# Second expert layer: sorted rows that carry the residual and are scattered straight into the output

## The chip, the cores and the metric

The kernel runs on one core of a Trainium2 chip (trn2). Times are device microseconds (us) of one execution; lower is better. A time given as a median is that of several runs without a look inside; the profile is one further execution, recorded instruction by instruction.

## The reference, cut to what matters

The input has 4096 tokens (8 sequences of 512) of 128 float32 numbers. Two layers follow one another. Each adds to the running sum `x` an attention and an expert layer, both of the layer-normed `x`. The first layer's two attentions and its 32 experts (four per token) are not touched by the change. In the second layer one attention (no softmax, a Laplacian function instead) and 8 experts work, of which each token takes the one with the highest router logit:

```python
normed = _layernorm(hidden_states, ln_w, ln_b)
xf = normed.reshape(-1, h)
logits = xf @ router_w
top_idx = jnp.argmax(logits, axis=-1)
top_score = jax.nn.sigmoid(jnp.max(logits, axis=-1))
def body(acc, ew):                      # once for each of the 8 experts
    g, u, d, e = ew
    w = jnp.where(top_idx == e, top_score, 0.0)[:, None]
    xe = xf * w
    hmid = jax.nn.silu(xe @ g) * (xe @ u)
    return (acc + hmid @ d, None)
...
x = x + _L1_attn_ref(xn, ...) + _L1_ffn_ref(xn, ...)
```

The kernel computes an expert only for the tokens that chose it, so the tokens have to be sorted by expert and their results put back in the order of the tokens.

## The kernel before, in words

Five instruction streams, one for each engine, are written by hand, and they meet in semaphores. VectorE is called DVE, ScalarE ACT, GpSimd POOL, TensorE PE; SyncE (SP) issues most DMAs. An engine executes its stream in order, so an instruction that waits holds up all that stand behind it.

The stages follow one another: the attentions of the first layer, its experts on sorted rows, then the second layer in 8 rounds of 512 tokens (four tiles of 128), then the experts of the second layer on sorted rows, and the end.

**Second layer.** For each engine, `LAYER1` lists the steps of one round with a place in time; `layer1_steps` repeats the list every `PERIOD1 = 27` units and sorts all steps, so up to three rounds overlap. In a round POOL issues 16 `gather` steps (L691: rows of the first layer's expert results `ys0`, 128 rows each, into `yg`), and 4 `scatter` steps (L698). DVE adds the gathered rows to the round's residual `acc_all[:, r]` (`adds` L1607 the first 12 gathers, `stats` L1610 the last 4), norms the sum, and the attention and the shared expert follow. `top1` finds each token's expert, `rank` its place among the sorted rows (`slots1`). ACT's `xes` writes the scaled, normed token into `xes`; DVE puts the token's number behind it. A row in `xes` has `ROW1 = P + 4` = 132 numbers (528 bytes). POOL's `scatter` writes four tiles of such rows by `slots1` into `xs1` in DRAM. Steps 26.7 to 37 of a round are the places of its scatters, and gathers of a round r stand at 27r - 32.3 to 27r - 7.1, so scatters of one round stand among the gathers of the next but one. `fin` (L1706, step 47.1 on DVE) adds the attention and the shared expert to `acc_all[:, r]`; that is the last step of a round.

**Tables.** When all 8 rounds are through, PE and DVE turn the count of rows of each expert into tables in three turns (`expert_tables`): where its unused tail begins (`tail1_i`), and for each of 40 tiles the expert and the first row. SP then writes zeros behind the rows of each expert (`zero_tails`, L503) and waits for them.

**Sorted experts.** 40 tiles of 128 sorted rows, four in a group, 10 groups. SP loads a group (`load_rows1`, L561) into one of three buffers `zin1`. PE transposes it, multiplies it with the weights of its expert, ACT and DVE form the gated product, PE transposes that and multiplies by the third weight, and DVE copies the result to `y1_tm` (L1741). POOL scatters each tile by its tokens' numbers into `ys1` in DRAM (L705); rows that only fill a tile up go to a place behind the tokens (`apart1`, L1718 and L1720). When all have landed, SP loads `ys1` back, now in the order of the tokens (`yk`, L575), DVE adds each round to `acc_all` (L1744), and SP stores the sum to `out` (L579).

Of the kernel before, what the change touches and what calls it, by code (L numbers as in the profile page):

```python
# [12 lines left out]
I32 = mybir.dt.int32  # L13
# [37 lines left out]
ROW1 = P + 4  # L51
# [7 lines left out]
def attention_steps(rounds):  # L59
# [48 lines left out]
    for g in range(GROUPS * rounds):  # L108
# [8 lines left out]
        for t in range(TT):  # L117
# [20 lines left out]
            + tuple(("scatter", at) for at in (26.7, 30.6, 33.1, 37)),  # L138
}


def layer1_steps(engine, rounds):

    got = []
    for r in range(rounds):
        seen = {}
        for what, at in LAYER1[engine]:
            seen[what] = seen.get(what, -1) + 1
            got.append((PERIOD1 * r + at, (what, r, seen[what])))
    return [step for at, step in sorted(got)]  # L150
# [7 lines left out]
def build(nc, io, out):  # L158
# [9 lines left out]
    MISC1 = order_of(order1["PE"], ("xfT", "router", "rank"))  # L168
# [5 lines left out]
    ys1 = nc.dram_tensor("ys1", (TOKENS + TILES1 * P, P), F32, kind="Internal").ap()  # L174
    ctx = ExitStack()
    with ctx:
# [63 lines left out]
        ids_first = sb("ids_first", [P, TT, ROW1 - P], I32)  # L240
# [8 lines left out]
         mask1, base1, sc1, cvec, zin1, xinT1, sg1, hm1, hmT1, y1_tm, ends1, past1, width1, expert1_i,  # L249
         place1_i, tail1_i, count1, slots1, choice1, slot1f, tokens1, apart1, yg, biasl, w_l1, rows1,  # L250
         _, prep_t, prep_e, onehot, relc, shift, _, yk) = region(
# [30 lines left out]
             ("zin1", [P, 3, 4, ROW1], F32), ("xinT1", [P, 2, T], F32), ("sg1", [P, 4, 2 * P], F32),  # L282
             ("hm1", [P, 2, 4, 2 * P], F32), ("hmT1", [P, 2, 2 * T], F32), ("y1_tm", [P, 2, 4, P], F32),
# [4 lines left out]
             ("slots1", [P, TT], I32), ("choice1", [P, TT], F32), ("slot1f", [P, TT], F32), ("tokens1", [P, TILES1], I32), ("apart1", [P, 4], F32),  # L288
# [3 lines left out]
            [("home_place", [P, LAP_PLACE], F32), ("yk", [P, rounds, TT, P], F32)])  # L292
# [58 lines left out]
        table_pe = sem("table_pe")  # L351
# [36 lines left out]
        scattered1 = sem("scattered1")  # L388
# [10 lines left out]
        zin1_full = [sem(f"zin1_full{i}") for i in range(3)]  # L399
# [10 lines left out]
        gathered1 = [sem(f"gathered1_{i}") for i in range(rounds)]  # L410
        out_ready = sem("out_ready")
        out_stored = sem("out_stored")
# [56 lines left out]
        def _(sp):  # L469
# [86 lines left out]
            def load_rows1(s):  # L556
                places = nc.values_load_multi_w_load_instructions(
                    place1_i[0:1, 4 * s:4 * s + 4], [SP_ENGINE], min_val=0, max_val=CAP * E1,
                    skip_runtime_bounds_check_because="the row is cut off at the tile of zeros")[1]
                for j in range(4):  # L560
                    sp.dma_start(zin1[:, s % 3, j, :], xs1[bass.ds(places[j], P), :]).then_inc(zin1_full[s % 3], 16)  # L561
# [12 lines left out]
            for r in range(rounds):  # L574
                sp.dma_start(yk[:, r, :, :], ys1[T * r:T * (r + 1), :].rearrange("(t p) c -> p t c", p=P))\  # L575
                    .then_inc(gathered1[r], 16)
            for r in range(rounds):
                sp.wait_ge(out_ready, r + 1)
                sp.dma_start(out[r].rearrange("(t p) c -> p t c", p=P), acc_all[:, r, :, :]).then_inc(out_stored, 16)  # L579
            sp.wait_ge(out_stored, rounds * 16)  # L580

        @block.gpsimd
        def _(pool):
# [12 lines left out]
            pool.iota(ids_first[:, :, :], [[P, TT], [0, ROW1 - P]], base=0, channel_multiplier=1)  # L596
# [111 lines left out]

        @block.scalar
        def _(act):  # L710
# [109 lines left out]
            for what, r, n in order1["ACT"]:  # L820
# [33 lines left out]
                elif what == "xes":  # L854
                    act.wait_ge(score_ready, r + 1)
                    act.wait_ge(side2_full, SIDE2["xeT", r, 0] + 1)
                    if r:
                        act.wait_ge(scattered1, r * TT * 16)
                    for t in range(TT):
                        ins = act.activation(xes[:, t, 0:P], pair[:, 1, t * P:(t + 1) * P], ACT.Copy, scale=sc1[:, t:t + 1])  # L860
# [53 lines left out]
        def _(pe):  # L914
# [229 lines left out]
            for what, r, n in order1["PE"]:  # L1144
# [50 lines left out]
                elif what == "rank":  # L1195
# [5 lines left out]
                              start=False, stop=True).then_inc(misc1_full, 1)  # L1201
                elif what in ("up0", "up1"):
# [38 lines left out]
            for n in range(3):  # L1241
                expert_tables(E1, TILES1, cums1[:, TT, :], width1, past1, n).then_inc(table_pe, 1)
                pe.wait_ge(table_dve, 4 + n)
            of_group1 = {}
            for s in range(SORT1 + 3):
                if s < SORT1:
                    pe.wait_ge(zin1_full[s % 3], 64 * (s // 3 + 1))
                    if s >= 1:
                        pe.wait_ge(xinT1_ready, s)
                    for j in range(4):  # L1250
                        ins = pe.transpose(ring1[:, 0, j * P:(j + 1) * P], zin1[:, s % 3, j, 0:P], ident[:, :])
                    ins.then_inc(xinT1_full, 1)
# [37 lines left out]
        def _(dve):  # L1290
# [310 lines left out]
            for what, r, n in order1["DVE"]:  # L1601
# [55 lines left out]
                elif what == "rank":  # L1657
# [6 lines left out]
                    if r:  # L1664
                        dve.wait_ge(scattered1, r * TT * 16)
                    dve.tensor_scalar(xes[:, :, P:ROW1].bitcast(I32), ids_first[:, :, :], float(T * r), None, ALU.add)
                    dve.tensor_copy(slots1[:, :], slot1f[:, :]).then_inc(rows1_ready, 1)
# [41 lines left out]
            for n in range(3):  # L1709
                dve.wait_ge(table_pe, n + 1)  # L1710
                expert_tables(E1, TILES1, 2 * P, tail1_i, count1, ends1, width1, past1, expert1_i, place1_i, n)
            for s in range(SORT1 + 3):
                if s < SORT1:
                    dve.wait_ge(xinT1_full, s + 1)
                    if s >= 2:
                        dve.wait_ge(gu_full, 4 * (s - 1))
                    ids = zin1[:, s % 3, :, P].bitcast(I32)
# [85 lines left out]
```

## Time and profile before

| | us |
|---|---|
| median of 3 runs | 2173.02 (2172.45 to 2176.05) |
| the profiled execution's own time | 2178.49 |
| its span, first to last instruction | 2176.7 |
| PE busy | 1895.7 (87%) |
| DVE busy | 1353.0 (62%) |
| ACT busy | 1127.2 (52%) |
| POOL busy | 939.6 (43%) |

The shares are means over stages with different limits. The second layer runs from about 1809 to 2066 us, the sorted experts from 2074 to 2160, the end from there. An instruction that issues a DMA on POOL counts as busy while POOL writes the transfer's descriptors; on SP it does not count.

### The profile page before, as it was taken

To read this page: it belongs to the slowest core of one execution; us is meant where nothing else is said; L and a number is where in the kernel's file an instruction comes from. 1 tells how busy PE (TensorE), PEld (TensorE's weight loads), DVE (VectorE), ACT (ScalarE), POOL (GpSimd) and SP (SyncE) were. 2 spreads that over 40 slices of the span, in tenths; PEclk is the share of its full clock that TensorE was granted. 3 is DMA by queue.
4 is the path that set the end of the run, shared out by engine and by line. 5 is a ranking of instruction groups with operands and counts; after the bars stand their busy time and mean duration, and the time that the engine had idled before them with its cause. 6 is when DMAs were issued, how large, how long until landed. Compare 5 with 4: busy or idle time off the path is not lost.

```text
span 2176.7 us, 29137 instructions
## 1 busy us (share of the span) xinstructions
PE 1895.7 (87%) x9518; PEld 1248.9 (57%) x9518; DVE 1353.0 (62%) x2827; ACT 1127.2 (52%) x1956; POOL 939.6 (43%) x1115
## 2 busy tenths in 40 slices
PE   4999899999989998999899999989996794777584
PEld 2665576556656655665566556656663783444353
DVE  5556756675676567656855675666644345888643
ACT  1454555555555555554555555555555342888721
POOL 4332445254433544352535154433623346777224
PEclk9999999999999999999999999999998796888787
DMA  1000000000000000000000000000022772111033
GB/s 47 1 1 6 1 7 12 8 3 11 8 6 3 11 13 1 6 12 9 1 8 12 7 3 11 8 0 4 10 67 77 212 204 81 48 48 47 16 79 108
DMA packets 89711, 66.11 MB, mean 30 GB/s; under 512 B 11405, under 2 KB 81818, under 8 KB 89562
## 3 DMA queue, kind: packets, MB, share of 16 engines
q1 hardware_dynamic: 71866, 39.11, 6.4%
q0 software_dynamic: 10496, 21.58, 3.3%
q10 hardware_dynamic: 7200, 3.54, 0.6%
q8 instruction: 79, 1.29, 0.3%
q14 instruction: 70, 0.57, 0.1%
HBM read 35.67 MB, written 28.53 MB: 29 GB/s over the span
## 4 chain that ended last, share of the span: by engine, by line
PE 62%; DVE 15%; POOL 9%; issue 6%; SPq 4%; ACT 2%; DMA 2%; POOLq 0%; DVEq 0%; ACTq 0%
PE ring L1011 10%; PE acc L1051 10%; PE ring L1034 8%; PE ring L1038 5%; PE ring L1039 5%; PE ring L1040 5%; POOL yg L691 5%; DVE negmax L1478 4%; PE ring L1014 3%; DVE rot_a L1469 2%; DVE rot_b L1470 2%; PE misc L949 2%; SPq L518 2%; POOL xs L698 1%; PE misc L956 1%
## 5 line engine op out<-in xcount | busy, mean ns | idle before, releaser
L1478 DVE TENSOR_REDUCE negmax<-ring 128x1 f32<-128x512 f32 x1024 | 693.6, 687 | 444.9 <-PE ring L1011 250.1
L752 ACT ACTIVATE probs<-ring 128x512 f32<-128x512 f32 x1024 | 604.0, 597 | 609.9 <-PE ring L1040 408.7
L1011 PE MATMUL ring<-kmask,qrep 96*128 96x512 f32 x1024 | 456.0, 445 | 74.0 <-DVE negmax L1478 72.3
L1034 PE MATMUL ring<-qrep,kmask 128*128 128x512 f32 x1024 | 417.5, 408 | 10.5 <-ACT probs L752 8.8
L1011 PEld LDWEIGHTS ring<-kmask,qrep 96*128 96x128 f32 x1024 | 194.0, 189 | 284.8 <-DVE negmax L1478 156.0
L594 POOL TENSOR_TENSOR pool_spare<-neghalf 128x1 f32<-128x1 f32 x64 | 12.4, 194 | 585.4 <-ACT krep L745 583.1
L640 POOL TENSOR_TENSOR rot_a<-rot_a,rot_b 128x512 f32<-128x512 f32 x128 | 163.7, 1279 | 211.5 <-DVE rot_b L1470 211.0
L1051 PE MATMUL acc<-probs,vext 128*9 128x512 f32 x2048 | 250.6, 608 | 0.0
L1034 PEld LDWEIGHTS ring<-qrep,kmask 128*128 128x128 f32 x1024 | 195.6, 191 | 66.7 <-ACT qrep L761 14.8
L645 POOL TENSOR_TENSOR u_lo<-rot_a,u_hi 128x512 fp32r<-128x512 f32 x128 | 165.7, 1294 | 99.0 <-ACT u_hi L757 99.0
L1014 PE MATMUL ring<-pos_hi,u_hi 128*128 128x512 f32 x512 | 203.9, 398 | 0.0
L1038 PE MATMUL ring<-u_hi,pos_hi 128*128 128x512 f32 x512 | 203.0, 396 | 0.0
L1039 PE MATMUL ring<-u_hi,pos_lo 128*128 128x512 f32 x512 | 202.5, 396 | 0.0
L1040 PE MATMUL ring<-u_lo,pos_hi 128*128 128x512 f32 x512 | 201.4, 393 | 0.0
L634 POOL TENSOR_SCALAR kmask<-krep,headmask 128x512 fp32r<-128x512 f32 x256 | 173.2, 693 | 0.0
L691 POOL DMA_INDIRECT yg<-ys,slots x128 | 134.6, 1052 | 46.7 <-issue 38.4
L663 POOL DMA_INDIRECT xs<-xk,slots x128 | 128.1, 1000 | 48.7 <-issue 29.4
L757 ACT ACTIVATE u_hi<-rot_a 128x512 fp32r<-128x512 f32 x128 | 80.6, 629 | 103.7 <-POOL rot_a L640 103.7
L1051 PEld LDWEIGHTS acc<-probs,vext 128*9 128x9 f32 x2048 | 43.9, 90 | 130.4 <-issue 113.1
L1040 PEld LDWEIGHTS ring<-u_lo,pos_hi 128*128 128x128 f32 x512 | 96.2, 188 | 23.8
L1039 PEld LDWEIGHTS ring<-u_hi,pos_lo 128*128 128x128 f32 x512 | 96.1, 188 | 22.5
L1038 PEld LDWEIGHTS ring<-u_hi,pos_hi 128*128 128x128 f32 x512 | 97.0, 190 | 20.6
(307 smaller groups left out, 2763.8 us busy)
## 6 DMA issues: line engine op xcount, KB each, us to landing
ys<-y_tm SPq DMA_DIRECT2D x40, 256.0 KB, 2.6
zin<-xs SPq DMA_DIRECT2D x120, 64.0 KB, 2.1
zin<-xs SPq DMA_DIRECT2D x40, 66.0 KB, 1.9
zin<-xs ACTq DMA_DIRECT2D x40, 64.0 KB, 2.4
xs<-zeros SPq DMA_DIRECT2D x33, 64.0 KB, 1.6
x_in<-in_x SPq DMA_DIRECT2D x8, 256.0 KB, 2.8
xs<-xk,slots POOLq DMA_INDIRECT x128, 2.3
yg<-ys,slots POOLq DMA_INDIRECT x128, 2.6
```

Of the source, the lines that this page charges most:

```text
L634: ins = pool.tensor_scalar(kmask[:, HG * (g % 3) + h, :], krep[:, :], headmask[:, h:h + 1], 1.0, ALU.mult, ALU.mult)
L645: pool.tensor_tensor(u_lo[:, u_of(g), n, :], rot_a[:, k % 2, :], u_hi[:, u_of(g), n, :].bitcast(F32), ALU.subtract).then_inc(ulo_ready, 1)
L691: pool.indirect_dma_start(yg[:, b, k, t, :], None, ys0, bass.IndirectOffsetOnAxis(slots0[:, r, c:c + 1], 0),).then_inc(gathered[b][k // 3] ...
L752: act.activation(probs[:, i % NPROB, :], ring2[:, i % 2, :], ACT.Exp, scale=float(HD) ** -0.5).then_inc(ring2_free, 1)
L1011: ins = pe.matmul(ring1[:, r % 2, :], qrep[0:96, g % 3, t * P:(t + 1) * P], kmask[0:96, HG * (g % 3) + h, :], start=True, stop=not rel(g))
L1014: ins = pe.matmul(ring1[:, r % 2, :], u_hi[:, u_of(g), h, t * P:(t + 1) * P], pos_hi[:, :], start=False, stop=True)
L1034: ins = pe.matmul(ring2[:, r % 2, :], kmask[:, HG * (g % 3) + h, at_keys], qrep[:, g % 3, :], start=True, stop=not rel(g))
L1038: pe.matmul(ring2[:, r % 2, :], pos_hi[:, at_keys], u_hi[:, u, h, :], start=False, stop=False)
L1039: pe.matmul(ring2[:, r % 2, :], pos_lo[:, at_keys], u_hi[:, u, h, :], start=False, stop=False)
L1040: ins = pe.matmul(ring2[:, r % 2, :], pos_hi[:, at_keys], u_lo[:, u, h, :], start=False, stop=True)
L1051: ins = pe.matmul(acc[32 * h:32 * h + HD + 1, :], vext[:, KIND[g], n, HG * HEADS_OF[g] + h, :], probs[:, (g * 16 + HG * n + h) % NPROB, :] ...
L1478: dve.tensor_reduce(negmax[:, g % 2, t, h:h + 1], ring1[:, r % 2, :], AX.X, ALU.max, negate=True).then_inc(ring1_free, 1)
```

## The change: what it does

- A sorted row grows to `ROW1 = HEAD1 + P` = 260 numbers (1040 bytes): the scaled token, the token's number, and behind them the residual. `fin` writes its sum into the row in `xes` instead of `acc_all`; `xes` and `slots1` are doubled.
- POOL's scatters of a round move from steps 26.7 to 37 to steps 50 to 54.5, and wait for `fin` of their round. Step 50 of a round r stands behind all gathers of round r + 2 and the first two of round r + 3.
- The three turns of the tables become steps of the last round on PE and DVE.
- The loads of sorted rows have six buffers instead of three, and a buffer is free when its group's result is written.
- DVE adds the row's residual to the expert's result as it takes it out of PSUM. POOL scatters the sum into `out`; a row whose number is beyond the last token is left out by a bound on the index (`bounds_check`). The two instructions for such rows become one copy.
- `ys1`, the load of `yk`, the eight additions and the eight stores at the end go.

```diff
-ROW1 = P + 4
+HEAD1 = P + 4
+ROW1 = HEAD1 + P
+NZIN1 = 6
...
-            + tuple(("scatter", at) for at in (26.7, 30.6, 33.1, 37)),
+            + tuple(("scatter", at) for at in (50, 51.5, 53, 54.5)),
...
+TABLES1 = {"PE": (28.6, 29.6, 31), "DVE": (28.8, 29.8, 31.2)}
...
+        if r == rounds - 1:
+            for n, at in enumerate(TABLES1.get(engine, ())):
+                got.append((PERIOD1 * r + at, ("table", r, n)))
...
-             ("xes", [P, TT, ROW1], F32), ("lg", [P, TT, E1], F32), ("m81", [P, TT, 8], F32), ("i81", [P, TT, 8], U32),
+             ("xes", [P, 2, TT, ROW1], F32), ("lg", [P, TT, E1], F32), ("m81", [P, TT, 8], F32), ("i81", [P, TT, 8], U32),
...
             zero_tails(E1, tail1_i, xs1, ROW1, 2 + E0 + E1, 2)
-            sp.wait_ge(scattered1, rounds * TT * 16)
+            for b in range(2):
+                sp.wait_ge(scattered1[b], rounds // 2 * TT * 16)
             sp.wait_ge(table_dve, 6)
-            for s in range(3):
+            for s in range(NZIN1):
                 load_rows1(s)
-            for s in range(SORT1 - 3):
-                sp.wait_ge(xinT1_full, s + 1)
-                sp.wait_ge(xinT1_ready, s + 1)
-                load_rows1(s + 3)
+            for s in range(SORT1 - NZIN1):
+                sp.wait_ge(y1_ready, s + 1)
+                load_rows1(s + NZIN1)
             for i in range(2):
                 sp.wait_ge(y1_stored[i], 64 * len(range(i, SORT1, 2)))
-            for r in range(rounds):
-                sp.dma_start(yk[:, r, :, :], ys1[T * r:T * (r + 1), :].rearrange("(t p) c -> p t c", p=P))\
-                    .then_inc(gathered1[r], 16)
-            for r in range(rounds):
-                sp.wait_ge(out_ready, r + 1)
-                sp.dma_start(out[r].rearrange("(t p) c -> p t c", p=P), acc_all[:, r, :, :]).then_inc(out_stored, 16)
-            sp.wait_ge(out_stored, rounds * 16)
...
                         pool.wait_ge(xes_ready, r + 1)
+                        pool.wait_ge(fin_free, r + 1)
                     pool.indirect_dma_start(
-                        xs1, bass.IndirectOffsetOnAxis(slots1[:, n:n + 1], 0), xes[:, n, :], None,
-                        ).then_inc(scattered1, 16)
+                        xs1, bass.IndirectOffsetOnAxis(slots1[:, r % 2, n:n + 1], 0), xes[:, r % 2, n, :], None,
+                        ).then_inc(scattered1[r % 2], 16)
...
-                        ys1, bass.IndirectOffsetOnAxis(tokens1[:, 4 * g + j:4 * g + j + 1], 0), y1_tm[:, g % 2, j, :], None,
-                        ).then_inc(y1_stored[g % 2], 16)
+                        out.rearrange("b t c -> (b t) c"), bass.IndirectOffsetOnAxis(tokens1[:, 4 * g + j:4 * g + j + 1], 0),
+                        y1_tm[:, g % 2, j, :], None, bounds_check=TOKENS - 1, oob_is_err=False).then_inc(y1_stored[g % 2], 16)
...
-                    if r:
-                        act.wait_ge(scattered1, r * TT * 16)
+                    if r >= 2:
+                        act.wait_ge(scattered1[r % 2], r // 2 * TT * 16)
...
+                elif what == "table":
+                    pe.wait_ge(table_dve, 3 + n)
+                    pe.wait_ge(misc1_free, MISC1[what, r, n])
+                    expert_tables(E1, TILES1, cums1[:, TT, :], width1, past1, n).then_inc(misc1_full, 1)
...
             pe.wait_ge(fin_free, rounds)
-            for n in range(3):
-                expert_tables(E1, TILES1, cums1[:, TT, :], width1, past1, n).then_inc(table_pe, 1)
-                pe.wait_ge(table_dve, 4 + n)
...
-                    if r:
-                        dve.wait_ge(scattered1, r * TT * 16)
+                    if r >= 2:
+                        dve.wait_ge(scattered1[b], r // 2 * TT * 16)
...
+                elif what == "table":
+                    dve.wait_ge(misc1_full, MISC1[what, r, n] + 1)
+                    expert_tables(E1, TILES1, 2 * P, tail1_i, count1, ends1, width1, past1, expert1_i, place1_i, n)
+                    dve.wait_ge(table_dve, 4 + n)
+                    dve.tensor_copy(spare[:, :], neghalf[:, 0:1]).then_inc(misc1_free, 1)
...
-                    dve.tensor_tensor(acc_all[:, r, :, :], acc_all[:, r, :, :], tiles(pair[:, 1, :]), ALU.add)\
+                    dve.tensor_tensor(xes[:, b, :, HEAD1:ROW1], acc_all[:, r, :, :], tiles(pair[:, 1, :]), ALU.add)\
                         .then_inc(fin_free, 1)
...
-                    after(dve.scalar_tensor_tensor(apart1[:, :], ids, float(TOKENS), tiles_f[:, 4 * s:4 * s + 4],
-                                                   ALU.is_ge, ALU.mult))
-                    dve.tensor_tensor(tokens1[:, 4 * s:4 * s + 4], ids, apart1[:, :], ALU.add)
+                    dve.tensor_copy(tokens1[:, 4 * s:4 * s + 4], zin1[:, s % NZIN1, :, P].bitcast(I32))
...
-                    dve.tensor_copy(flat(y1_tm[:, g % 2, :, :]), ring1[:, 1, :]).then_inc(y1_ready, 1)
-            for r in range(rounds):
-                dve.wait_ge(gathered1[r], 16)
-                dve.tensor_tensor(acc_all[:, r, :, :], acc_all[:, r, :, :], yk[:, r, :, :], ALU.add)\
-                    .then_inc(out_ready, 1)
+                    dve.tensor_tensor(y1_tm[:, g % 2, :, :], tiles(ring1[:, 1, :]), zin1[:, g % NZIN1, :, HEAD1:ROW1], ALU.add)\
+                        .then_inc(y1_ready, 1)
```

## Rows read from the trace of the kernel before

**Rows 1.** The page's first line: span and instructions.

```profile
span 2176.7 us, 29137 instructions
```

**Rows 2.** The end of the chain of waits: start us, us, what.

```profile
2142.59 0.70 DVE y_tm L1741
...
2143.56 0.95 POOL ys L705
...
2157.44 2.24 DMA ys<-y_tm,tokens
...
2170.43 0.69 DVE acc_all L1744
```

**Rows 3.** Busy time (instructions) in two stretches: PE, PEld, DVE, ACT, POOL; clock, DMA.

```profile
1900.00:1950.00 50.00, 37.84 (x143) 22.42 (x141) 42.45 (x127) 43.78 (x56) 38.85 (x37) 0.83 0.18 48
...
2100.00:2150.00 50.00, 47.52 (x279) 34.50 (x277) 24.53 (x46) 11.85 (x22) 30.32 (x33) 1.00 0.20 59
```

**Rows 4.** POOL's instructions in time: start us, us, line [idle before].

```profile
1809.08 1.01 POOL L691 DMA_INDIRECT yg<-ys,slots  x1 [7.99 <-DMA ys<-y_tm]
...
1856.28 1.00 POOL L698 DMA_INDIRECT xs<-xes,slots  x1 [0.30 <-issue]
...
1999.07 2.26 POOL L698 DMA_INDIRECT xs<-xes,slots  x1 [0.30 <-issue]
...
2017.15 1.24 POOL L691 DMA_INDIRECT yg<-ys,slots  x1 [0.30 <-issue]
...
2045.23 0.95 POOL L698 DMA_INDIRECT xs<-xes,slots  x1 [0.31 <-issue]
```

**Rows 5.** DVE's waits from 1880 to 2018 us: total, times, longest.

```profile
DVE acc_all L1607 <- DMA yg<-ys,slots: 9.7, 4, 3.5
...
DVE acc_all L1610 <- DMA yg<-ys,slots: 3.0, 4, 0.8
```

**Rows 6.** The chain of waits from the last `fin` into the sorted experts.

```profile
2065.27 0.70 DVE acc_all L1706
...
2071.51 1.82 DMA xs<-zeros
...
2077.81 1.81 DMA zin<-xs
2079.67 1.12 PE ring L1251 x4
```

**Rows 7.** DVE's instructions in time, second layer.

```profile
1871.07 0.68 DVE L1706 TENSOR_TENSOR acc_all<-acc_all,pair 128x512 f32<-128x512 f32 x1
...
1998.99 1.48 DVE L1692 SCALAR_TENSOR_TENSOR la<-ls,lt 128x1280 f32<-128x1280 f32 x1
...
2014.62 2.14 DVE L1607 TENSOR_TENSOR acc_all<-acc_all,yg 128x512 f32<-128x512 f32 x3 [3.45 <-DMA yg<-ys,slots]
...
2051.77 1.49 DVE L1692 SCALAR_TENSOR_TENSOR la<-ls,lt 128x1280 f32<-128x1280 f32 x1 [5.35 <-ACT ls L872]
...
2070.24 0.17 DVE L1367 TENSOR_SCALAR place_i<-past 1x40 int32<-1x40 f32 x1
```

**Rows 8.** Line L1706 alone, from 1890 to 1915 us: its second instruction.

```profile
L1706 DVE TENSOR_TENSOR acc_all<-acc_all,pair x1: 677/677/677, 1901.5 to 1901.5; 128x512 f32<-128x512 f32 x1
```

**Rows 9.** Groups of instructions by line, 2074 to 2177 us: count, busy us, mean ns.

```profile
L705 POOL DMA_INDIRECT ys<-y_tm,tokens x40 | 38.3, 958 | 71.4 <-DVE y_tm L1741 61.6 <-issue 9.8
...
L1728 DVE TENSOR_TENSOR hm<-sg,pair 128x512 f32<-128x512 f32 x10 | 6.9, 687 | 10.4 <-ACT sg L904 10.4
```

**Rows 10.** DMA issues: count, KB each, median us to landing.

```profile
zin<-xs SPq DMA_DIRECT2D x120, 64.0 KB, 2.1
...
x_in<-in_x SPq DMA_DIRECT2D x8, 256.0 KB, 2.8
...
yk<-ys SPq DMA_DIRECT2D x8, 256.0 KB, 6.1
```

**Rows 11.** POOL during the sorted experts, in time: start us, us, line [idle before].

```profile
2137.47 0.96 POOL L705 DMA_INDIRECT ys<-y_tm,tokens  x1 [1.79 <-DVE y_tm L1741]
```

**Rows 12.** The page's groups: a small POOL instruction.

```profile
L594 POOL TENSOR_TENSOR pool_spare<-neghalf 128x1 f32<-128x1 f32 x64 | 12.4, 194 | 585.4 <-ACT krep L745 583.1
```

More of the change, by code:

```diff
@@ L167, in build @@
     PROJ = order_of(steps, ("proj",))
-    MISC1 = order_of(order1["PE"], ("xfT", "router", "rank"))
+    MISC1 = order_of(order1["PE"], ("xfT", "router", "rank", "table"))
     SIDE1 = order_of(order1["PE"], ("xn1T", "v1l", "vs"))
@@ L239, in build @@
         spare = sb("spare", [P, 1])
-        ids_first = sb("ids_first", [P, TT, ROW1 - P], I32)
+        ids_first = sb("ids_first", [P, TT, HEAD1 - P], I32)
         pool_spare = sb("pool_spare", [P, 1])
@@ L248, in build @@
          xn1, z1, xfT, xn1T, qkT, q1T, k1T, ls1, ls2, v1, o1, _, lz, la, lt, lp, sgn, sg, hm, xes, lg, m81, i81,
-         mask1, base1, sc1, cvec, zin1, xinT1, sg1, hm1, hmT1, y1_tm, ends1, past1, width1, expert1_i,
-         place1_i, tail1_i, count1, slots1, choice1, slot1f, tokens1, apart1, yg, biasl, w_l1, rows1,
-         _, prep_t, prep_e, onehot, relc, shift, _, yk) = region(
+         mask1, base1, sc1, cvec, ends1, past1, width1, expert1_i,
+         place1_i, tail1_i, count1, slots1, choice1, slot1f, tokens1, yg, biasl, w_l1, rows1,
+         _, prep_t, prep_e, onehot, relc, shift, zin1, xinT1, _, sg1, hm1, hmT1, y1_tm) = region(
             [("u_hi", [P, 2, HG, T], F32R), ("u_lo", [P, 2, HG, T], F32R),
@@ L287, in build @@
              ("count1", [E1, 32], F32),
-             ("slots1", [P, TT], I32), ("choice1", [P, TT], F32), ("slot1f", [P, TT], F32), ("tokens1", [P, TILES1], I32), ("apart1", [P, 4], F32),
+             ("slots1", [P, 2, TT], I32), ("choice1", [P, TT], F32), ("slot1f", [P, TT], F32), ("tokens1", [P, TILES1], I32),
              ("yg", [P, 2, TOPK, TT, P], F32), ("biasl", [P, T], F32), ("w_l1", [P, 2, P], F32), ("rows1", [P, 1, P], F32)],
@@ L291, in build @@
              ("onehot", [MAX_BUCKETS, T + P], F32), ("relc", [MAX_BUCKETS, 1], F32), ("shift", [P, 2, SHIFTS], F32)],
-            [("home_place", [P, LAP_PLACE], F32), ("yk", [P, rounds, TT, P], F32)])
+            [("zin1", [P, NZIN1, 4, ROW1], F32), ("xinT1", [P, 2, T], F32)],
+            [("behind_weights", [P, 2 * E0 * P + (E1 + 1) * 6 * P], F32), ("sg1", [P, 4, 2 * P], F32),
+             ("hm1", [P, 2, 4, 2 * P], F32), ("hmT1", [P, 2, 2 * T], F32), ("y1_tm", [P, 2, 4, P], F32)])
         assert cursor[0] <= nc.sbuf_usable_end, (cursor[0], nc.sbuf_usable_end)
@@ L387, in build @@
         s2_ready = sem("s2_ready")
-        scattered1 = sem("scattered1")
+        scattered1 = [sem(f"scattered1_{b}") for b in range(2)]
         gates_full = sem("gates_full")
@@ L398, in build @@
         o1_ready = sem("o1_ready")
-        zin1_full = [sem(f"zin1_full{i}") for i in range(3)]
+        zin1_full = [sem(f"zin1_full{i}") for i in range(NZIN1)]
         y1_stored = [sem(f"y1_stored{i}") for i in range(2)]
@@ L409, in build @@
         y1_ready = sem("y1_ready")
-        gathered1 = [sem(f"gathered1_{i}") for i in range(rounds)]
-        out_ready = sem("out_ready")
-        out_stored = sem("out_stored")
         (C_BQ, C_BK, C_GA, C_BA, C_G1, C_B1, C_BQK, C_GM0, C_GM1, C_BE0, C_BE1, C_LW, C_LB, C_Z, C_LN5, C_HALF, C_S1, C_S2) = range(18)
@@ L594, in settle @@
                 pool.tensor_tensor(pool_spare[:, :], neghalf[:, 0:1], neghalf[:, 0:1], ALU.add)
-            pool.iota(ids_first[:, :, :], [[P, TT], [0, ROW1 - P]], base=0, channel_multiplier=1)
+            pool.iota(ids_first[:, :, :], [[P, TT], [0, HEAD1 - P]], base=0, channel_multiplier=1)
             pool.memset(neghalf[:, :], -0.5).then_inc(pool_prep, 1)
@@ L856, in _ @@
                     act.wait_ge(side2_full, SIDE2["xeT", r, 0] + 1)
-                    if r:
-                        act.wait_ge(scattered1, r * TT * 16)
+                    if r >= 2:
+                        act.wait_ge(scattered1[r % 2], r // 2 * TT * 16)
                     for t in range(TT):
-                        ins = act.activation(xes[:, t, 0:P], pair[:, 1, t * P:(t + 1) * P], ACT.Copy, scale=sc1[:, t:t + 1])
+                        ins = act.activation(xes[:, r % 2, t, 0:P], pair[:, 1, t * P:(t + 1) * P], ACT.Copy, scale=sc1[:, t:t + 1])
                     ins.then_inc(xes_ready, 1)
@@ L1246, in _ @@
                 if s < SORT1:
-                    pe.wait_ge(zin1_full[s % 3], 64 * (s // 3 + 1))
+                    pe.wait_ge(zin1_full[s % NZIN1], 64 * (s // NZIN1 + 1))
                     if s >= 1:
@@ L1250, in _ @@
                     for j in range(4):
-                        ins = pe.transpose(ring1[:, 0, j * P:(j + 1) * P], zin1[:, s % 3, j, 0:P], ident[:, :])
+                        ins = pe.transpose(ring1[:, 0, j * P:(j + 1) * P], zin1[:, s % NZIN1, j, 0:P], ident[:, :])
                     ins.then_inc(xinT1_full, 1)
@@ L1663, in _ @@
                     after(dve.tensor_reduce(slot1f[:, :], base1[:, :, :], AX.X, ALU.add))
-                    if r:
-                        dve.wait_ge(scattered1, r * TT * 16)
-                    dve.tensor_scalar(xes[:, :, P:ROW1].bitcast(I32), ids_first[:, :, :], float(T * r), None, ALU.add)
-                    dve.tensor_copy(slots1[:, :], slot1f[:, :]).then_inc(rows1_ready, 1)
+                    if r >= 2:
+                        dve.wait_ge(scattered1[b], r // 2 * TT * 16)
+                    dve.tensor_scalar(xes[:, b, :, P:HEAD1].bitcast(I32), ids_first[:, :, :], float(T * r), None, ALU.add)
+                    dve.tensor_copy(slots1[:, b, :], slot1f[:, :]).then_inc(rows1_ready, 1)
+                elif what == "table":
[3 more added lines that the diff above has]
+                    dve.tensor_copy(spare[:, :], neghalf[:, 0:1]).then_inc(misc1_free, 1)
                 elif what in ("sim", "simb"):
@@ L1705, in _ @@
                     dve.wait_ge(side2_full, SIDE2["fin", r, 0] + 1)
-                    dve.tensor_tensor(acc_all[:, r, :, :], acc_all[:, r, :, :], tiles(pair[:, 1, :]), ALU.add)\
+                    dve.tensor_tensor(xes[:, b, :, HEAD1:ROW1], acc_all[:, r, :, :], tiles(pair[:, 1, :]), ALU.add)\
                         .then_inc(fin_free, 1)
-            for n in range(3):
-                dve.wait_ge(table_pe, n + 1)
-                expert_tables(E1, TILES1, 2 * P, tail1_i, count1, ends1, width1, past1, expert1_i, place1_i, n)
             for s in range(SORT1 + 3):
```

8 lines of the change are left out of this document (2 added, 6 removed).

## The prediction

> **What bounds the kernel now.** I read the page first, then the chain of waits backwards from its end, then busy times by stage, then POOL and DVE in order of time, because the change touches nothing before the second layer. Of the span [rows 1], that is the last sixth.
>
> The end: DVE takes the third last group's result at 2142.59, and from 2143.56 POOL issues 12 scatters back to back (groups 8 to 10), of which the last is issued at 2157.44 and landed 2.24 us later, at 2159.68 [rows 2]. All that follows, up to 2176.7, is the way through DRAM once more: load `yk`, add, store. So 17.0 us of the chain lie behind the last scatter.
>
> The sorted experts: PE is busy 47.5 of 50 us and POOL 30.3 [rows 3]. PE sets the pace of a group, and POOL only sets the last three.
>
> The second layer: no engine looks full by its busy time (ACT 43.8 of 50, DVE 42.5, POOL 38.9) [rows 3]. But POOL has 37 instructions there with 0.30 us between them, 11.1 us, and 38.9 + 11.1 is 50: POOL never rests. It issues 128 gathers and 24 scatters from 1809.08 until the last gather at 2017.15 [rows 4], 151 gaps in 208.1 us, a mean slot of 1.378 us and 27.6 us for a round's 20. DVE does wait for the gathers, 9.7 us in 4 waits and 3.0 us in 4 more, 3.2 us per round [rows 5]. So POOL's queue paces this stage, and the others have about 3 us to spare in each round.
>
> Between the two stages: from the end of the last `fin` at 2065.97 to PE's second group at 2079.67 pass 13.7 us. In the middle, at 2073.33, the zeros written behind each expert's rows land [rows 6]; until then the three turns of the tables and those zeros are on the path.
>
> **The change part by part.**
>
> *The end.* The last scatter goes to `out`, so what remains behind its landing is SP's wait for it. Removed are 17.0 us, less under 0.1 for SP to see the landing: -16.9 us. The 16 transfers and 8 additions had no cover here, so all of it is gained.
>
> *Fewer scatters ahead of the last gather.* Before, gathers of round r end at 27r - 7.1, behind the scatters of rounds up to r - 2, which end at 27(r - 2) + 37. Now they stand behind rounds up to r - 3, which end at 27(r - 3) + 54.5. So from round 2 on each round's last gather has four scatters fewer ahead of it; for round 7 that is 20 in place of 24. An undisturbed scatter takes 0.95 us and 0.31 us of gap [rows 4]; four are 5.0 us. By the mean slot they would be 5.5. I take 5.0, the row of the scatter itself. The others follow: DVE still waited 3.45 us for round 7's first gathers [rows 7], and what is up to 5.0 earlier in round 2 has five rounds, with 3.2 us to spare in each, to take effect. From round 7's last gather to its `fin` no gather is waited for, so this stretch keeps its length: `fin` ends 5.0 us earlier.
>
> Slow slots exist: a scatter at 1999.07 took 2.26 us [rows 4] while DVE ran an operation on two tiles of SBUF from 1998.99 [rows 7]. I leave their cost where it is, since DVE's operations stay and meet whichever POOL instruction is then due. The Trainium skill ("SBUF — State Buffer", section "Who interferes with whom") has a rule for such a pair: a DVE instruction with two SBUF inputs contends with a GpSimd instruction that reads SBUF, and the one that comes second is blocked. The trace agrees so far that the 2.26 us scatter began 0.08 us behind that DVE operation; by the rule the sum has four undisturbed slots, 5.0, and without it the mean slots, 5.5.
>
> *The scatters' new wait.* POOL now waits at `fin` of round r ahead of scatters of round r, and 14 gathers of round r + 3 are queued behind. Is it late? The first scatter was POOL's 37th instruction, at 1856.28 [rows 4]; now it is the 51st, 14 slots later: 1856.28 + 14 x 1.378 = 1875.6. Round 0's `fin` ended at 1871.75 [rows 7], 3.8 us ahead. Round 1's turn comes 20 slots later, at 1903.1, its `fin` ended at 1902.2 [rows 8] and will end earlier, since DVE no longer waits for gathers in that stretch. The wait is free; what covers it is POOL's own queue. Without that cover it would cost at most the 5.0 us. The reuse of `xes` moves with it: ACT's `xes` and DVE's `rank` of round r + 2 wait for the scatters of round r. Those stand at 54.5 at the latest and `xes` at 54 + 23.3 = 77.3, so 22.8 units, some 23 us, are there for a landing of 2.24: free too. Behind them on ACT and DVE the whole round would be queued.
>
> *Wider rows on POOL.* No row shows 1040 bytes. A 512-byte row costs 0.958 us in the final scatters [rows 9], a 528-byte row 0.95 [rows 4]: nothing for 16 bytes within 0.01 us. Bound above: 0.01 per 16 bytes makes 0.32 us for 512 more, times 24 scatters on the path (20 ahead of the last gather, 4 of round 7) is 7.7 us. Below is nothing. I take nothing, because the two rows lie level.
>
> *From `fin` to the sorted experts.* The tables now run during round 7. They took from 2065.97 to 2070.41, 4.4 us of DVE and PE in turns [rows 6, 7]; DVE idles 5.35 us ahead of 2051.77 while ACT works on that round's Laplacian [rows 7], and they fit there. Without that cover they cost 4.4. SP's zeros, eight issues, follow them and land before `fin`; nothing else is in SP's queue. New on the path: POOL wakes (0.3, as from 2143.29 to 2143.56 [rows 2]), three slots of 1.26 (3.8), landing 2.24, SP 0.1, and then from SP's first table read to PE's second group 6.34, as before (2073.33 to 2079.67). That is 12.8 against 13.7. Wider transfers: 256 KB take 2.8 us and 64 KB 2.1 [rows 10], 0.0036 us per KB, so 64 KB more add 0.23, once for the scatter and once for the load. Result 13.2: -0.5 us. Bound above: eight `yk` loads, 2048 KB, passed from 2159.7 to 2170.4, 191 KB per us; if PE's first two groups (eight loads, 512 KB more) went at that rate, they would land 2.7 us later.
>
> *The sorted experts.* PE's work per group is unchanged. DVE's addition reads PSUM and SBUF like the product of 0.687 us [rows 9], in place of a copy of 0.70 [rows 2]; one small copy replaces two small operations on an engine busy half the time. Six buffers refilled after a group's result instead of three after its transposition: three groups of PE lie between, so the loads stay hidden. The bound on the index is new on POOL. In the pace of the groups POOL idles 1.79 us per group [rows 11], 0.45 us per scatter, so there it is free; at the end it counts 12 times. Lower bound nothing (a gain of the left-out rows is excluded, since issue and not landing sets the 12). Upper bound: a further small POOL instruction per scatter, 0.194 us [rows 12], times 12 is 2.3 us. I take nothing: the scatter already reads every index.
>
> **Sum.** -16.9 - 5.0 - 0.5 = -22.4 us. The profiled execution took 2178.49, 1.8 more than its span, and 5.5 more than the median of 2173.02; so 2156.1 there, and 2150.6 for the median.
>
> **The rivals.**
>
> 1. *The second layer does not give its 5.0 us*: POOL stands at `fin`, or PE, ACT or DVE is the next bound. For it speaks the narrow 0.9 us of round 1; against it that the wait for gathers disappears first. 2150.6 + 5.0 = 2155.6.
>
> 2. *POOL's new instructions cost a little more*: both upper bounds, 7.7 + 2.3: 2160.6. Half of it, 2155.6. For it: no row shows either form.
>
> 3. *Slower.* A row above 1 KB costs POOL two of today's instructions. 24 scatters times 1.26 us are 30.2 us ahead of the sorted experts: 2180.8. It becomes slower at all from 22.4 / 24 = 0.93 us per scatter. Against it stand the level rows of 512 and 528 bytes.
>
> 4. *The mean slot and less meeting with DVE*: five rounds lose some of their slow slots. A round's 20 slots take 27.6 us against 25.2 undisturbed; if half of these 2.4 us go in five rounds, 6 us: 2144.6.
>
> **How the numbers follow.** Chances: the forecast 0.68 (own range 2147 to 2155), rival 1 0.13, rival 2 0.10, rival 3 0.04, rival 4 0.05. The range 2146 to 2158 holds the forecast, rival 1, half of rival 2 and a little of rival 4, about 0.87. 0.2% of 2173.02 is 4.3 us, about what a measurement of this kernel can tell from no change. Faster by more than that 0.94, within it 0.02, slower 0.04: of the cases only rival 3 ends above.
>
> **What would show it.** The span should end within 0.3 us of the last scatter's landing. POOL's last gather should be issued near 2012 and not 2017, with no wait of POOL for `fin` before round 6; `fin` of round 7 should end near 2061, and PE's second group begin 13.2 us behind. The scatters of 1040 bytes should take 0.95 to 1.0 us where DVE doesn't disturb them, those with the bound 0.96. DVE's table steps should lie in the idle time ahead of the Laplacian's first product. The prediction is wrong if scatters take 1.3 us and more, or if the round's period grows beyond 27.6 us.

## The result, and the profile after

The changed kernel takes 2164.85 us (median of 5 runs, 2161.02 to 2167.06); the kernel before, run beside it, 2173.02 (2172.45 to 2177.26). The ratio is 0.9955 with an interval from 0.9941 to 0.9969: 8.2 us faster between the medians, 9.8 by the ratio, 6.7 to 12.8 by its interval. The prediction said 2150.6 and a range of 2146 to 2158; it was wrong, by 14 us, and the range does not hold the time. The profiled execution took 2164.85 us with this span, the answer to [rows 1]:

```profile
span 2163.1 us, 29141 instructions
```

POOL in order of time, beside [rows 4]: the first and the last gather with the scatter behind it, the scatters of the last round, the first and the last scatter of results (start us, us, line, operation, idle before):

```profile
1807.95 1.01 POOL L687 DMA_INDIRECT yg<-ys,slots  x1 [9.13 <-DMA ys<-y_tm]
...
1874.50 1.20 POOL L695 DMA_INDIRECT xs<-xes,slots  x1 [0.30 <-issue]
...
2010.65 1.25 POOL L687 DMA_INDIRECT yg<-ys,slots  x1 [0.30 <-issue]
2012.20 1.00 POOL L695 DMA_INDIRECT xs<-xes,slots  x1 [0.30 <-issue]
...
2060.72 0.96 POOL L695 DMA_INDIRECT xs<-xes,slots  x1 [21.46 <-DVE xes L1709]
...
2064.51 0.96 POOL L695 DMA_INDIRECT xs<-xes,slots  x1 [0.30 <-issue]
...
2093.18 0.99 POOL L702 DMA_INDIRECT out<-y_tm,tokens  x1 [27.71 <-DVE y_tm L1738]
...
2152.62 0.98 POOL L702 DMA_INDIRECT out<-y_tm,tokens  x1 [0.30 <-issue]
```

From first to last gather 202.70 us pass, where [rows 4] had 208.07: 5.4 less for a predicted 5.0. That the first gather stands 1.1 us earlier lies within the spread: in the eleven other profiles of this study it stands between 1806.5 and 1812.9.

From the last `fin` into the sorted experts, the chain of waits, beside [rows 6] (start us, us, what):

```profile
2059.22 0.70 DVE xes L1709
2059.94 0.04 POOLq L694
2059.99 0.73 issue
2060.72 0.96 POOL xs L695
...
2064.51 2.46 DMA xs<-xes,slots
...
2071.55 2.34 DMA zin<-xs
2073.89 0.04 issue
2073.94 1.11 PE ring L1249 x4
```

`fin` ends at 2059.92, 6.05 us earlier than before; PE's second group starts 14.0 us behind it, where 13.7 stood before and 13.2 was predicted. POOL starts 0.80 us behind `fin` instead of the 0.3 in the sum, and the wide scatter and the wide load land in 2.46 and 2.34 us.

The end is where most of the expected gain went. Busy times in the last 8 us (columns as in [rows 3]), and what the block's own end (L182, no line of the kernel's work) puts on POOL and SP (duration in ns three times, then start in us):

```profile
2155.00:2163.00 8.00, 0.00 (x0) 0.00 (x0) 0.00 (x0) 0.00 (x0) 0.00 (x0) 0.50 0.00 0
```

```profile
L182 POOLq DRAIN  x1: 15303/15303/15303, 2147.5 to 2147.5; - x1
L182 SPq COMPARE_BRANCH  x1: 42/42/42, 2154.8 to 2154.8; - x1
L182 SPq DRAIN  x1: 7/7/7, 2155.0 to 2155.0; - x1
L182 SPq EVENT_SEMAPHORE  x1: 17/17/17, 2163.0 to 2163.0; - x1
```

SP sees the last landing at 2154.8 and has done its part at 2155.0. Nothing computes and nothing moves after that, for 8 us. POOL's drain, taken up by its sequencer at 2147.5 while scatters were still queued, ends at 2162.8, and all engines wait for it in the barrier at the block's end. The kernel before has the same drain, in this row:

```profile
L176 POOLq DRAIN  x1: 16887/16887/16887, 2150.4 to 2150.4; - x1
```

It ended at 2167.3, 8.9 us behind the end of the last scatter's issue, and it was not on the path: the loads, additions and stores of [rows 2] ran beside it up to 2176.7. The change took its cover away.

### The profile page after: what moved, and what is told of

Its sections match the earlier page's. It is cut to its first block, busy times and chain, and to the rows that moved or that the text cites. A ratio compares the mean times of both kernels' runs of the same rounds, so it can differ in the third digit from the quotient of the medians.

```text
span 2163.1 us, 29141 instructions
## 1 busy us (share of the span) xinstructions
PE 1892.2 (87%) x9518; PEld 1249.5 (58%) x9518; DVE 1346.1 (62%) x2812; ACT 1126.5 (52%) x1956; POOL 939.9 (43%) x1115
## 4 chain that ended last, share of the span: by engine, by line
PE 61%; DVE 15%; POOL 11%; issue 7%; SPq 3%; ACT 2%; DMA 1%; POOLq 0%; ACTq 0%; DVEq 0%
PE ring L1008 10%; PE acc L1048 10%; PE ring L1031 8%; POOL yg L687 6%; PE ring L1035 5%; PE ring L1036 5%; PE ring L1037 5%; DVE negmax L1476 5%; PE ring L1011 3%; DVE rot_a L1467 2%; DVE rot_b L1468 2%; PE misc L946 2%; SPq L520 1%; POOL xs L695 1%; PE misc L953 1%
## 5 line engine op out<-in xcount | busy, mean ns | idle before, releaser
L1031 PEld LDWEIGHTS ring<-qrep,kmask 128*128 128x128 f32 x1024 | 195.5, 191 | 65.3 <-ACT qrep L758 13.9
L1036 PEld LDWEIGHTS ring<-u_hi,pos_lo 128*128 128x128 f32 x512 | 96.1, 188 | 22.4
```

Source lines behind the costliest of these rows:

```text
L1031: ins = pe.matmul(ring2[:, r % 2, :], kmask[:, HG * (g % 3) + h, at_keys], qrep[:, g % 3, :], start=True, stop=not rel(g))
L1036: pe.matmul(ring2[:, r % 2, :], pos_lo[:, at_keys], u_hi[:, u, h, :], start=False, stop=False)
```

## The experiments

The numbers of stages come from the profile of each kernel, the ratios from timed runs beside the kernel before on the same chip.

**The changed kernel without the drain** (twice).

```diff
-        block = ctx.enter_context(nc.Block())
+        block = ctx.enter_context(nc.Block(no_gpsimd_drain=True))
```

> The changed kernel, whose block ends without POOL's drain and the barrier around it. Theory (the drain): in the changed kernel's trace the last scatter lands near 2154.8 and the span ends at 2163.1, 8 us later, with POOL's drain as the only thing that is under way; without it the 8 us go, so about 16 us below the kernel before (ratio near 0.9925), and the span ends within 0.5 us of the last landing. Rival (a fixed cost of an end behind scatters, whatever waits for it): still 8 us from the landing to the end, and the ratio of the changed kernel, 0.9955.

Measured: 2157.93 us, ratio 0.9918 (0.9903 to 0.9932). The last scatter, and the block's end:

```profile
2153.53 0.98 POOL L702 DMA_INDIRECT out<-y_tm,tokens  x1 [0.30 <-issue]
```

```profile
L182 SPq COMPARE_BRANCH  x1: 42/42/42, 2155.7 to 2155.7; - x1
L182 SPq DRAIN  x1: 7/7/7, 2155.9 to 2155.9; - x1
```

The span ends at 2156.2, 0.5 us behind the landing and 2.67 behind the start of the last issue, where the changed kernel has 10.48. The 8 us were the drain's or its barrier's; a drain written by hand, below, tells the two apart.

> The changed kernel without the block's drain once more, beside the one with the early drain: a second ratio and profile. By the parts (5.3 in layer 2, 16.6 behind the last scatter's issue, 1 us lost between) 21 us below before and 8 below the changed kernel, ratio 0.990 to 0.9905; the first measurement said 0.9918 with an interval from 0.9903 to 0.9932.

Measured: 2158.11 us, ratio 0.9921 (0.9902 to 0.9940), 2.71 us from last issue to end. Both ratios make 17 to 18 us, and the expected 21 lies at the far end of both intervals. In the profiles, from POOL's first gather to the end, the two take 346.0 and 344.8 us and the kernel before 367.6, which is 21.6 and 22.8 more. Part of what the ratios lack stands ahead of the second layer: the first gather is at 1810.18 and 1812.55 here, and at 1809.08 in the kernel before.

**The kernel before without the drain** (the same edit).

> The kernel before, whose block ends without POOL's drain. Theory (the drain is hidden there): it ran from the last scatter's issue to 2167.3, while the loads, additions and stores ran to 2176.7; so no change, at most 1 us less for the barrier. Rival (the drain slows the transfers beside it, or the barrier itself is dear): 2 us or more below the kernel before. Beside it, its profile is a second look at the kernel before up to its last 20 us: if the profiled execution on which the prediction stood was a long one by chance, this one starts layer 2 earlier or spends less in it.

Measured: 2175.09 us, ratio 1.0000 (0.9987 to 1.0012). Where the drain had cover, no cost of it shows. Its profile begins the gathers at 1806.48 and takes 366.5 us from there to its end, 1.1 less than the profiled execution of before.

**A drain by hand in place of the block's.**

```diff
+        block = ctx.enter_context(nc.Block(no_gpsimd_drain=True))
...
+            pool.drain()          # behind the last scatter
```

> As the changed kernel without the block's own drain, but with a drain on POOL written by hand behind its last scatter, as the kernel has one in its middle, which ended 2.0 us after its last scatter's issue. Theory A (the price belongs to the drain that the block makes at its end): the drain ends with the landing, 2 us behind the issue, and the time is that of the kernel without a drain, 16 us below before. Theory B (any drain behind these scatters takes 9 us): 8 us below before, as the changed kernel.

Measured: 2162.64 us, ratio 0.9943 (0.9930 to 0.9956); the last scatter's issue starts at 2150.39 and the span ends 10.41 us later.

```profile
L705 POOLq DRAIN  x1: 15297/15297/15297, 2145.3 to 2145.3; - x1
```

It ends at 2160.6, 9.2 us behind the end of the last issue: theory B. The price is the drain's, whoever writes it, and not the barrier's.

**POOL waits for the landing ahead of the drain.**

```diff
+            for i in range(2):
+                pool.wait_ge(y1_stored[i], 64 * len(range(i, SORT1, 2)))
```

> The changed kernel, with POOL waiting for its last scatters to land before the block's drain begins (the wait that SP has anyway). Theory A (the drain is a fixed stretch of about 9 us from when POOL comes to it): it begins 1.2 us later, behind the landing, and the span ends about 1 to 2 us later than the changed kernel's: 11.5 us from the last scatter's issue to the end instead of 10.48. Theory B (the drain's end hangs on the last scatter's issue): 10.4 as before this edit. Theory C (the drain waits for nothing but the landing, only slowly): it ends with the landing, 2.7 us behind the last issue as without a drain.

Measured: 2166.20 us, ratio 0.9946 (0.9926 to 0.9965); 11.83 us from the last issue to the end.

```profile
L182 POOLq COMPARE_BRANCH  x1: 50/50/50, 2154.8 to 2154.8; - x1
L182 POOLq DRAIN  x1: 9221/9221/9221, 2155.0 to 2155.0; - x1
```

Theory A. With every transfer landed and POOL idle, the drain still takes 9.22 us from its start: it does not wait for data. The Trainium skill ("VectorE: DVE Perf Modes", section "The DRAIN you can't avoid") gives about 12 ns for the drains that the runtime itself puts at the two ends of a program, on all five engines. The drains at this block's end belong to the kernel, and in this trace they take 7 ns on SP, 700 on DVE and 9221 on POOL, so that figure does not carry over to them.

**A drain inside the sorted experts.**

```diff
+                if g == 2:
+                    pool.drain()          # no drain at the block's end
```

> The changed kernel without the block's drain, with one drain by hand behind the scatters of the third of the 11 groups, where PE sets the pace and POOL idles 1.69 us per group. Theory A (a drain behind these scatters takes 9 us wherever it stands): POOL's next scatter begins 9 us behind the end of the last, 7 us later than without it, and the groups behind it follow back to back until POOL has caught up. Theory B (only at the program's end is it long; the one in the kernel's middle ended 2.0 us behind its last issue): the next scatter begins 2 to 2.5 us behind, at most 1 us late.

Measured in the profile (one run, 2157.12 us; the groups are 10, not 11):

```profile
2109.15 0.98 POOL L702 DMA_INDIRECT out<-y_tm,tokens  x1 [0.30 <-issue]
2117.88 0.98 POOL L702 DMA_INDIRECT out<-y_tm,tokens  x1 [7.75 <-DVE y_tm L1740]
```

```profile
L706 POOLq DRAIN  x1: 10405/10405/10405, 2106.7 to 2106.7; - x1
```

It ends 7.0 us behind the issue, so it is long here too, though less than 9. POOL caught up before the end: 2.65 us from the last issue to the end, and the last issue stands at 2152.65. So a drain's length seems to depend on something that grew from here to the end.

**A drain in POOL's idle time**, ahead of the sorted experts, with the block's drain kept.

```diff
+            pool.drain()
             for g in range(SORT1):
                 pool.wait_ge(y1_ready, g + 1)
```

> The changed kernel with its block's drain, and one more drain by hand where POOL has nothing to do: behind the last scatter of layer 2 and ahead of the sorted experts' first, some 28 us of idle time. Theory A (a drain takes a stretch of its own, 9.2 us at the end of this program, whatever was drained before): 10.5 us from the last scatter's issue to the end, the time of the changed kernel. Theory B (a drain is paid for each indirect transfer since the drain before it: 200 behind the one in the middle, 9.2 us, 46 ns each; 172 where it stood behind the third group, 7.0 us): the early one takes 6 to 7.4 us under cover, the last one has 40 left and takes some 2 us, 3 us from the last issue to the end, and 7 us less than the changed kernel. Against B stands the drain in the middle, 2.0 us behind 128 transfers.

Measured: 2156.18 us, ratio 0.9909 (0.9896 to 0.9922). The last scatter of layer 2, the first and the last of the results, and both drains:

```profile
2068.83 0.96 POOL L695 DMA_INDIRECT xs<-xes,slots  x1 [0.30 <-issue]
2097.49 0.99 POOL L703 DMA_INDIRECT out<-y_tm,tokens  x1 [27.69 <-DVE y_tm L1739]
...
2156.91 0.98 POOL L703 DMA_INDIRECT out<-y_tm,tokens  x1 [0.30 <-issue]
```

```profile
L699 POOLq DRAIN  x1: 9507/9507/9507, 2066.2 to 2066.2; - x1
```

```profile
L182 POOLq DRAIN  x1: 9392/9392/9392, 2151.8 to 2151.8; - x1
```

The early one ends at 2075.7, 5.9 us behind its last issue, inside the 27.7 us in which POOL waits anyway. The one at the end now ends 3.3 us behind its last issue instead of 9.2, and the span 4.49 us behind its start instead of 10.48: 6.0 us won by one line. Theory A is out. Theory B has the direction; its size for 40 transfers (2 us) was too small.

**Both drains, none at the end.**

> The kernel with a drain by hand behind the third group and none at the block's end, and one more drain in POOL's idle time ahead of the sorted experts. Theory A (a length of its own for every drain here): again 7 us behind the last issue, POOL's next scatter 7.75 us behind the end of the last. Theory B (paid for each transfer since the drain before): 12 transfers are left, under 1 us, so that POOL's next scatter starts when its data are there, 1.7 us behind the last.

Measured in the profile (one run, 2155.83 us):

```profile
2108.82 0.98 POOL L703 DMA_INDIRECT out<-y_tm,tokens  x1 [0.30 <-issue]
2112.36 0.98 POOL L703 DMA_INDIRECT out<-y_tm,tokens  x1 [2.55 <-issue]
```

```profile
L707 POOLq DRAIN  x1: 5216/5216/5216, 2106.3 to 2106.3; - x1
```

Behind the third group the drain now ends 1.7 us behind the issue, where it was 7.0 without the early one, and POOL's next scatter starts 2.55 us behind the last instead of 7.75 (theory B said 1.7). So an earlier drain makes a later one shorter, and over these runs the length grows with the indirect transfers since the drain before: 1.7 us for 12, 3.3 for 40, 5.9 for 160, 7.0 for 172, 9.2 for 200. The time since that drain grows with them, and no run holds the two apart. It is no fixed price per transfer (0.056 us each from 12 to 40, 0.037 from 40 to 200), and the drain in the kernel's middle, 2.0 us behind 128 scatters that are spread over 1400 us, does not fit into the row. Its surroundings, in the kernel before:

```profile
1641.71 1.28 POOL L656 TENSOR_TENSOR x_tm<-x_tm,rows 128x512 f32<-128x512 f32 x1
1661.41 1.10 POOL L663 DMA_INDIRECT xs<-xk,slots  x1 [18.42 <-DVE slots L1529]
...
1683.40 0.96 POOL L663 DMA_INDIRECT xs<-xk,slots  x1 [0.30 <-issue]
```

```profile
L666 POOLq DRAIN  x1: 14203/14203/14203, 1672.1 to 1672.1; - x1
```

POOL computes between these scatters, for the last time at 1641.71, and only 16 of the 128 stand behind that; in the stretches of the other drains no computing instruction of POOL stands between the transfers. If only the transfers behind POOL's last computing instruction counted, 2.0 us for 16 would fit between 1.7 for 12 and 3.3 for 40. No run tests that, so it stays open, as do the spacing of the scatters and that they are scatters and not gathers.

**The order alone**: the new places of the scatters, two buffers, six load buffers and the tables' new place, but rows of 528 bytes without the residual and the old end.

```diff
-ROW1 = HEAD1 + P
+ROW1 = HEAD1
...
-dve.tensor_tensor(xes[:, b, :, HEAD1:ROW1], acc_all[:, r, :, :], tiles(pair[:, 1, :]), ALU.add)
+dve.tensor_tensor(acc_all[:, r, :, :], acc_all[:, r, :, :], tiles(pair[:, 1, :]), ALU.add)
...                       (ys1, yk, the 8 additions and the stores as in the kernel before)
```

> The new order in layer 2 (scatters of a round behind its fin, two buffers, tables during the last round, six buffers for the sorted rows) with the old rows of 528 bytes and the old end (result to its own place in DRAM, loaded, added, stored). Theory (the order gives what the sum said): 5.0 to 5.4 us from the last gather and 0.4 from fin to the sorted experts, so 5 to 6 us below before, ratio 0.9973; last gather issued 200 to 203 us behind the start of POOL's gathers instead of 208.1. Rival (the order gives nothing between medians, and the 8.2 us of the whole change are all from its end, 16.9 less the drain's 8): no difference from before.

Measured: 2169.62 us, ratio 0.9966 (0.9953 to 0.9980), 4.4 to 10 us less. From first to last gather 202.62 us, against 208.07 and 207.14 in two profiles with the old order. The order gives its 5 us; the rival is out. It also prices two other terms:

```profile
L714 POOL DMA_INDIRECT ys<-y_tm,tokens x40 | 38.3, 957 | 48.6 <-DVE y_tm L1753 38.8 <-issue 9.8
```

The same group in the changed kernel:

```profile
L702 POOL DMA_INDIRECT out<-y_tm,tokens x40 | 39.3, 983 | 48.8 <-DVE y_tm L1738 39.4 <-issue 9.5
```

A scatter with the bound, into `out`, is 26 ns longer, 0.3 us over the last 12. And from `fin` to PE's second group the narrow rows take 13.4 us in this one profile, the wide ones 14.0: 0.6 for the width. (In all nine profiles with wide rows and covered tables it is 13.9 to 15.8 us, with a median of 14.1.)

**The tables behind the last `fin` again.**

```diff
-TABLES1 = {"PE": (28.6, 29.6, 31), "DVE": (28.8, 29.8, 31.2)}
+TABLES1 = {}                  # and the three turns behind the last fin, as before
```

> The changed kernel with the three turns of the tables behind the last fin again, as before. The prediction named 4.4 us as their price without cover: from the last fin to PE's second group 14.0 + 4.4 = 18.4 us. Rival (the way through the tables and the zeros, which took 13.7 in the kernel before, runs beside the new way through POOL's four scatters, which takes 14.0, and the longer of the two counts): 14.0 to 14.5.

Measured: 2165.28 us, ratio 0.9938 (0.9913 to 0.9962). From `fin`'s end (2060.73) to PE's second group (2076.84) 16.1 us pass, 2.1 more than in the changed kernel's first profile and 1.5 more than in its second (below): between the two theories.

```profile
2060.03 0.70 DVE xes L1713
...
2066.33 3.54 DMA xs<-zeros
```

The zeros land 9.1 us behind `fin`, and SP's loads start there; the scatters run beside them. By this one profile the cover is worth some 2 us and not 4.4; the longest of the nine profiles with covered tables is under 0.4 us shorter. The times do not settle it: 2165.28 here and 2161.43 for the changed kernel beside it (below), with ratios whose intervals overlap.

**The changed kernel once more.**

> The changed kernel once more, beside the others on this chip, for its ratio and a second profile. Theory (the parts add up): 5.3 us less from POOL's first gather to its last, 8.8 less behind the last scatter's issue, 1 more between, so 12 below before from the first gather on, and 11 to 12 in the medians (ratio 0.9945 to 0.995). Rival (the first measurement's 8.2 us are the true ones, and some 4 us are lost ahead of the second layer, in stages that the change doesn't touch): 0.996, and POOL's first gather some 3 to 4 us later than in the kernel before.

Measured: 2161.43 us, ratio 0.9926 (0.9905 to 0.9946). From its first gather, at 1806.91, to its end 352.9 us, 14.7 less than before (the first profile: 355.2, 12.4 less). No late start shows in this profile. Over all profiles the rival is weakened and not out: the first gather stands at 1809.5 in the mean of the eleven with the new order (1806.8 to 1812.9), and at 1809.08 and 1806.48 in the two with the old, which are too few to tell 2 us from the spread. This interval overlaps the first one only narrowly; the kernel before had a median of 2180.52 beside these runs and of 2173.02 beside the first. Its 46 timed executions in all lie between 2170.05 and 2183.21, median 2175.9.

## Why the prediction was wrong

**The end: the step that failed.** "The last scatter goes to `out`, so what remains behind its landing is SP's wait for it." What remains is SP's wait and POOL's drain. Predicted were 16.9 us less; from the last scatter's issue to the end it went from 19.26 to 10.48 us, 8.8 less. Without the drain it is 2.67, 16.6 less. So the terms that were counted were right within 0.3, and one piece of work that was not counted takes their place for 7.8 us. The row of it stood in the trace of before, hidden: a drain that ended at 2167.3, 9.4 us ahead of the end. The prediction asked of each removed thing what covers it, and did not ask what the removed things covered.

**The baseline.** The second miss is the 5.5 us between the profiled execution and the median of three runs. The sum was made against 2178.49, which gives 2156.1, and then lowered to 2150.6, as if this difference belonged to the profile. Both values are ordinary ones: of the 46 executions, whose median is 2175.9, 11 lie above 2178.49 and 6 at 2173.02 or below. Profile against profile the sum can be followed: to 2156.1 come the drain's 7.8 us, 0.8 more on the way into the sorted experts, 0.3 for the bound and 0.3 at the end, less 0.4 in layer 2, which makes 2164.9, where the profiled execution took 2164.85. That it fits so closely is in part luck: the 0.45 us more from the last gather to `fin` and 0.6 more in the sorted experts that are not in it cancel with a first gather 1.1 us earlier. Between medians the sum is not confirmed in full: without the drain the changed kernel is 18.1 and 17.5 us below the kernel before, where the sum says 22.4. Part of what is missing stands ahead of the second layer, where their profiles begin the gathers at 1810.18 and 1812.55 and the two profiles with the old order at 1809.08 and 1806.48; no run shows whether that is the change or the spread.

**Fewer scatters ahead of the last gather:** right. 5.0 predicted, 5.4 between the two profiles, 5.5 between the mean of eleven profiles with the new order (202.1) and that of two with the old (207.6). POOL kept its pace without a rest up to the last gather. Rival 1 is out by it, and so is rival 4's 6 us more.

**The wait for `fin`:** right. POOL waits for it twice only, 38.5 us in total and 21.46 at most, ahead of the scatters of the last two rounds, when no gather is left behind them. The first scatter stands at 1874.50 (predicted 1875.6).

**Wider rows on POOL:** right. A scatter of 1040 bytes takes 0.96 us undisturbed, as one of 528; rival 3 is out. The slow slots stayed: up to 2018 us 38 of POOL's 152 instructions took over 1.15 us before and 39 after, 24 of them in either kernel beside DVE's four operations on `la`. No run separates the prediction's two counts, 5.0 by undisturbed slots and 5.5 by mean slots, since both lie within 0.5 us of the 5.4 measured.

**From `fin` to the sorted experts:** the sign was wrong. Predicted 0.5 less, measured 0.3 more (14.0 for 13.7; 14.6 in the second profile of the changed kernel): POOL's 0.8 us to its first scatter, not 0.3, and two wide transfers that cost 0.6, not 0.46. The tables without their cover were put at 4.4; 2.1 came, since they run beside the scatters.

**The sorted experts:** the bound costs about 26 ns per scatter and 0.3 us over the last 12; predicted was nothing, with 2.3 as upper bound. Rival 2 is out as a whole.

## What to carry to other kernels

Ahead of taking work off the end of a program, list what else ends there, on every engine's queue and at the block's exit, and at what time each of it would end by itself; the gain is what lies between the end of the old tail and the end of the next in line (here 2176.7 less 2167.3, 9.4 us, in the trace of before, where 8.8 came). Of POOL's drain look up the row even where it costs nothing today: behind indirect transfers it can be the next in line, and one more drain in an idle stretch can take most of it away (here 6.0 us for one line in the traces; with no drain at the block's end, 7.8). A difference between a profiled execution and the median of three runs is spread until more runs say otherwise, so it is no term of a sum.

Both versions are faster than the kernel before: the one with an early drain, 0.9909 (0.9896 to 0.9922), and the one without a drain at its end, 0.9918 and 0.9921. Against the changed kernel (0.9955 and 0.9926) the ratios alone do not settle it, since the interval of its second one, 0.9905 to 0.9946, overlaps theirs; the traces do, from the last issue to the end: 10.48 us, against 4.49 and 2.67.

## What the hardware showed that was not expected

A POOL drain with nothing in flight and nothing left to compute took 9.22 us, and a drain behind the same kind of scatters took only 1.7 to 3.3 us where another drain had stood 12 to 40 indirect transfers ahead. What the time goes into, no trace here shows. The trace counts no engine as busy in that time, and the drain's record begins when the sequencer comes to it, 5 us ahead of its engine's last scatter, so its duration of 15.3 us is no measure of what it costs: the end of the record, against the end of the last issue, is.
